# Centred node weights, hops that overlap by one body, and a bias moved from TensorE to POOL

## The diff under test

The four constants that the node rows take from a mean-free step (the columns of `wsC`, `b_self`, `a2`, `b2` and the rows of `ws2`) are centred once, so that every input of a norm has mean zero: the shift of the norm falls away for the nodes, and ScalarE scales only. The bias `b2` is no longer put into PSUM by one-row matmuls; POOL adds its centred row to `x3`. The hops run in one block, each begins one body before the last body of the one ahead has ended, in a shared body with its own order, and waits for that hop's table at its first load and gather. The tables of order of these hops and of the nodes are new; the extra bodies that the nodes need stand at the end.

```diff
     ("ln_bn", "bias"): {
-        "gather": (1, 1.64), "root_h": (1, 1.98), "scale_h": (1, 4.83), "biased": (4, 7.09), "turn": (1, 9.7),
...
+        "product": (3, 4.34), "root_h": (1, 7.04), "scale_h": (1, 7.32), "biased": (3, 7.91), "gather": (0, 9.09),
...
+HAND_ORDER = {
...
+                    rows_of = (wsC[:, :], row["L1_gnn_b_self"][:, :], row["L3_gnn_b2"][:, :], ws2[:, 0, :], ws2[:, 1, :])
+                    for k, x in enumerate(rows_of):
+                        last = dve.tensor_reduce(node_mean[:, k:k + 1], x, mybir.AxisListType.X, ALU.add)
...
+                    to = (wsC[:, :], bsC[:, :], b2C[:, :], ws2[:, 0, :], ws2[:, 1, :])
+                    for k, x in enumerate(rows_of):
+                        dve.tensor_scalar(to[k], x, node_mean[:, k:k + 1], None, ALU.subtract)
...
                 need(pool, Q(self.raw_read), u.done - 2)
-                hold(pool, Q)
+                if first(u.no) and self.after is not None:
+                    self.after.stored(pool)
+                hold(pool, S)
...
-                    last = act.activation(dst[:, j, :], src[:, j, :], ACT.Identity, bias=n_nm[p][:, at:at + 1],
-                                          scale=n_rs[p][:, at:at + 1])
...
+                    else:
+                        last = act.activation(dst[:, j, :], src[:, j, :], ACT.Copy, scale=n_rs[p][:, at:at + 1])
...
-                    pool.wait_ge(Q("a4_in"), u.done * 16)
+                    if self.edges:
+                        pool.wait_ge(Q("a4_in"), u.done * 16)
                     pool.wait_ge(Q("x3_done"), u.done)
-                    pool.tensor_tensor(n_x3b[:, 0:nt, :], n_x3[:, 0:nt, :], uh[:, 0:nt, :], ALU.add
+                    add = uh[:, 0:nt, :] if self.edges else over(b2C)
+                    pool.tensor_tensor(n_x3b[:, 0:nt, :], n_x3[:, 0:nt, :], add, ALU.add
                                        ).then_inc(Q("x3b_ready"), 1)
...
-                    for b in range(2):
-                        pe.matmul(psB0[:, b * GE:(b + 1) * GE], ones_mat[0:1, :], b2_wide[:, :], start=True, stop=False,
-                                  skip_group_check=True)
                     for j in range(UT):
                         for c in range(2):
                             last = pe.matmul(psB0[:, j * P:(j + 1) * P], n_hT[c][:, j, :], ws2[:, c, :],
-                                             start=False, stop=(c == 1), skip_group_check=True)
+                                             start=(c == 0), stop=(c == 1))
...
-                    need(act, Q("x3b_ready" if self.edges else "u3_ready"), u.done - 1)
+                    need(act, Q("x3b_ready"), u.done - 1)
...
+                    if not self.edges:
+                        dve.reciprocal(rs[:, :], n_sd[:, :]).then_inc(Q("scales"), 1)
+                        return
                     dve.reciprocal(rs[:, :], n_sd[:, :]).then_inc(Q("nodes_rs"), 1)
...
-                    if self.edges:
-                        dve.wait_ge(Q("x3b_ready"), u.done)
+                    dve.wait_ge(Q("x3b_ready"), u.done)
                     dve.wait_ge(Q("sage_done"), u.done)
...
+            def stretches():
+
+                start = 0
+                for n, seg in enumerate(segs):
+                    hop, hand = seg["hop"], n + 1 < len(segs)
+                    bodies = seg["bodies"] - hand - (n > 0)
+                    yield seg, start + (n > 0), bodies, [(hop, start, 1, 0)], seg["order"]
+                    start += seg["bodies"] - hand
+                    if hand:
+                        segs[n + 1]["hop"].after = hop
+                        before = start - seg["bodies"] + 1
+                        yield (None, start, 1, [(hop, before, 0.5, 0), (segs[n + 1]["hop"], start, 0.5, 10)],
+                               seg["hand_order"])
...
         lengths = [NU + max(at[0] for at in hop.plan.values()) for hop in chain]
-        spare = nodes.bodies - sum(lengths)
-        for k in range(len(lengths)):
-            lengths[k] += max(0, (spare + len(lengths) - 1 - k) // len(lengths))
...
-        segments(parts[0:3], more=True)
-        segments(parts[3:7])
+        lengths[-1] += max(0, nodes.bodies - sum(lengths) + len(lengths) - 1)
+        segments([segment(hop, nodes=nodes, bodies=length, order=NODE_ORDER[hop.front, hop.post],
+                          hand_order=HAND_ORDER[hop.front, hop.post]) for hop, length in zip(chain, lengths)])
```

More of the change, by code:

```diff
@@ L170 @@
+        "store": (3, 12.81), "turn": (2, 15.91), "new_x": (1, 19.33),
     },
     ("ln_self", "gelu"): {
[L172 to L175, removed]
+        "biased": (5, 0.83), "turn": (4, 2.86), "gather": (2, 3.89), "before_norm": (2, 4.07), "new_x": (3, 4.38),
@@ L176 @@
+        "gelu": (5, 7.31), "total": (4, 10.61), "root_h": (2, 10.89), "store_x": (3, 11.45), "scale_h": (2, 12.32),
+        "load": (0, 12.49), "self_turn": (1, 12.86), "store": (5, 13.74), "product": (4, 14.52), "scale_x": (3, 17.7),
+        "self_copy": (1, 19.09), "self_product": (1, 19.22),
     },
     ("weight", "gelu"): {
[L178 to L179 removed]
+        "weigh": (2, 3.59), "turn": (2, 7.62), "total": (2, 9.25), "gather": (1, 9.9), "gelu": (3, 13.06),
@@ L180 @@
+        "product": (2, 13.55), "store": (5, 14.84), "biased": (2, 18.47),
     },
     ("weight", "affine"): {
-        "biased": (2, 3.39), "gather": (0, 4.62), "shift": (2, 6.28), "weigh": (1, 6.95), "root_p": (2, 7.07),
-        "store": (2, 8.37), "turn": (1, 8.99), "total": (1, 14.26), "affine": (2, 16.81), "product": (1, 17.23),
+        "total": (1, 3.34), "weigh": (1, 4.79), "shift": (3, 6.32), "turn": (1, 7.75), "biased": (1, 9.51),
+        "store": (3, 14.33), "gather": (0, 14.92), "product": (1, 15.34), "root_p": (1, 16.15), "affine": (1, 17.08),
@@ L194 @@
+        "sage_turn": (0, 19.25),
     },
     "nodes": {
[5 rows of a table removed]
[3 rows of a table added]
+        "add0": (2, 12.17), "hidden1": (8, 13.06), "scale": (1, 15.78), "root": (1, 16.6), "second": (8, 17.09),
+        "dst_gather": (8, 17.19), "apply4": (10, 19.1), "dst_store": (10, 19.29), "load": (1, 19.41),
     },
@@ L213 @@
     ("ln_bn", "bias"): {
[L214 to L217, removed]
[4 rows of a table added]
     },
     ("ln_self", "gelu"): {
[4 rows of a table removed]
[4 rows of a table added]
     },
     ("weight", "gelu"): {
[4 rows of a table removed]
[3 rows of a table added]
+        "dst_gather": 17.19, "apply4": 19.1, "dst_store": 19.29, "load": 19.41,
     },
     ("weight", "affine"): {
[4 rows of a table removed]
[3 rows of a table added]
+        "dst_gather": 18.02, "apply4": 18.08, "second": 19.25, "dst_store": 19.81,
     },
     ("ln_add", "scale"): {
[3 rows of a table removed]
-        "dst_gather": 18.92, "second": 19.55, "copy0": 19.62, "load": 19.89,
[4 rows of a table added]
     },
     ("sage", "bias"): {
[3 rows of a table removed]
-        "dst_gather": 17.56, "apply4": 17.57, "scale": 19.88,
[3 rows of a table added]
+        "dst_store": 19.32, "second": 19.34, "scale": 19.89, "stats1": 19.98,
+    },
+}
+HAND_ORDER = {
+    ("ln_bn", "bias"): {
[4 rows of a table added]
+    },
+    ("ln_self", "gelu"): {
+        "store": 0.34, "turn3": 1.01, "apply3": 1.66, "sum2": 2.73, "turn0": 3.89, "hidden0": 4.1, "sum1": 4.12,
+        "hidden1": 5.9, "copy3": 6.88, "relu0": 7.16, "second": 8.64, "product0": 9.79, "relu1": 11.06,
+        "dst_gather": 13.94, "add0": 14.39, "root": 15.9, "scale": 16.01, "dst_store": 16.02, "add3": 16.99,
+        "sum3": 17.19, "stats1": 17.41, "load": 18.16, "apply4": 18.48, "copy0": 19.13,
+    },
+    ("weight", "gelu"): {
[3 rows of a table added]
+        "root": 18.52, "second": 19.02, "relu1": 19.11, "scale": 19.42, "sum1": 19.93,
+    },
+    ("weight", "affine"): {
[4 rows of a table added]
+    },
+    ("ln_add", "scale"): {
[4 rows of a table added]
+    },
+    ("sage", "bias"): {
[4 rows of a table added]
     },
@@ L338, in gnn_stack @@
         row_mean = sb("row_mean", [P, 2])
+        node_mean = sb("node_mean", [P, 6])
+        bsC = sb("bsC", [P, P])
+        b2C = sb("b2C", [P, P])
+        a2C = sb("a2C", [P, P])
         ws1 = sb("ws1", [P, 2 * P])
@@ L488, in _ @@
                     dve.wait_ge(S("col_means"), 1)
-                    dve.tensor_tensor(wsC[:, :], wsI[:, :], bank[5][:, 0:P], ALU.subtract)
+                    dve.tensor_tensor(wsC[:, :], wsI[:, :], bank[5][:, 0:P], ALU.subtract).then_inc(S("wsC_left"), 1)
+                    dve.wait_ge(S("wsC_left"), 1)
+                    rows_of = (wsC[:, :], row["L1_gnn_b_self"][:, :], row["L3_gnn_b2"][:, :], ws2[:, 0, :], ws2[:, 1, :])
+                    for k, x in enumerate(rows_of):
+                        last = dve.tensor_reduce(node_mean[:, k:k + 1], x, mybir.AxisListType.X, ALU.add)
+                    last.then_inc(S("node_sums"), 1)
+                    dve.wait_ge(S("node_sums"), 1)
+                    dve.tensor_scalar(node_mean[:, 0:5], node_mean[:, 0:5], 1.0 / P, None, ALU.mult
```

(151 more changed lines are left out.)

51 lines of the change are left out of this document (24 added, 27 removed), and 66 rows, old and new, of tables (HAND_ORDER, NODE_ORDER, PLAN).

## What the kernel has to compute

```python
x = _layernorm(x + L0(x, src, dst, edge_weight))      # three convolutions, batch norm
x = _layernorm(x + L1(x, src, dst))                   # x @ w_self.T + b_self + mean(h[src])
x = _layernorm(x + L2(x, src, dst))                   # four convolutions, gelu, own layernorm
x = _layernorm(x + L3(x, src, dst))                   # two SAGE layers, 128 -> 256 -> 128
return x
# a row without an edge into it:
#   u0 = x + c;                u1 = n0 @ (w_self.T + I) + b_self
#   u2 = n1 + a2;              u3 = n2 + relu(n2 @ w_self1 + b1) @ w_self2 + b2
#   with n_k the layernorm of u_k; the output is n_3
```

## The kernel as it stood

| | |
|---|---|
| median of three runs | 5126.48 us (5122.57 to 5126.98) |
| profiled execution | 5114.93 us, span 5113.1 us |
| PE / DVE / ACT / POOL busy | 69% / 72% / 52% / 60% |
| DMA | 634.43 MB, mean 124 GB/s |
| mean granted TensorE clock | 0.834 of full speed |

### Profiler output for the unedited kernel

One profiled execution on the slowest core, in us unless ns is written; L12 is line 12 of the kernel. 1 busy time (PEld: TensorE's weight loads), 2 busy tenths in 40 slices (PEclk: granted clock), 3 DMA queues, 4 the chain that ended last, 5 costly groups with the idle time before them and its releaser, 6 DMA issues. The chain is left out here.

```text
span 5113.1 us, 65771 instructions
## 1 busy us (share of the span) xinstructions
PE 3507.5 (69%) x18160; PEld 2604.2 (51%) x18160; DVE 3669.7 (72%) x6762; ACT 2657.7 (52%) x5630; POOL 3054.7 (60%) x2734
## 2 busy tenths in 40 slices
PE   0884444434437778787877887666787999958876
PEld 0332443333435556665665665555566566536654
DVE  7885545545579979987776877898888455458884
ACT  0001545545525558876776875444777444425554
POOL 0763757767676636636756766665775444416665
PEclk9997666656568789998888898777888999979988
DMA  3321323433344535543333432222555333235552
GB/s 121 106 92 32 103 91 118 128 100 125 121 147 168 168 118 172 184 138 109 123 119 98 134 125 79 93 93 89 182 192 171 102 106 105 93 109 182 181 170 77
DMA packets 238513, 634.43 MB, mean 124 GB/s; under 512 B 60749, under 2 KB 91306, under 8 KB 237409
## 3 DMA queue, kind: packets, MB, share of 16 engines
q1 hardware_dynamic: 152920, 477.53, 26.3%
q0 software_dynamic: 81536, 152.95, 11.1%
q10 hardware_dynamic: 3856, 1.64, 0.1%
HBM read 374.85 MB, written 258.59 MB: 124 GB/s over the span
## 5 line engine op out<-in xcount | busy, mean ns | idle before, releaser
L905 POOL DMA_INDIRECT raw<-tab_z,slot_idx x588 | 684.6, 1164 | 284.9 <-issue 172.6
L794 DVE BATCH_NORM_STATS2 n_st<-n_u 128x6 f32<-128x256 f32 x1960 | 694.8, 418 | 29.3 <-POOL n_u L1399 8.9
L905 POOL DMA_INDIRECT raw<-tab_g,slot_idx x588 | 586.7, 998 | 197.8 <-issue 171.3
L859 PE MATMUL wide<-w_L_gnn_W,agg 128*128 128x128 f32 x2352 | 439.9, 364 | 263.8 <-DVE agg L1230 256.6
L859 PEld LDWEIGHTS wide<-w_L_gnn_W,agg 128*128 128x128 f32 x2352 | 418.4, 274 | 306.5 <-DVE agg L1230 262.2
L1399 POOL TENSOR_TENSOR n_u<-n_xin,c_row 128x1024 f32<-128x1024 f32 x98 | 230.7, 2354 | 548.0 <-PE wide L853 545.3
L1320 ACT ACTIVATE n_x<-n_u,n_nm,n_rs 128x128 f32<-128x128 f32 x980 | 390.0, 480 | 191.6 <-DVE n_nm L1596 180.8
L1230 DVE TENSOR_TENSOR_SCAN agg<-same,agg,wide 128x1024 f32<-128x1024 f32 (+1 forms) x192 | 440.0, 2292 | 67.6 <-PE wide L1041 50.2
L1493 PEld LDWEIGHTS wide<-ws,n_hT 128*128 128x128 f32 x3136 | 442.8, 229 | 79.1 <-issue 79.1
L1482 PE MATMUL wide<-n_x3T,ws 128*128 128x512 f32 x784 | 410.0, 656 | 89.8 <-ACT n_x3T L1540 86.8
L1493 PE MATMUL wide<-ws,n_hT 128*128 128x128 f32 x3136 | 461.4, 317 | 0.0
(11 more groups left out here) (241 smaller groups left out, 8384.7 us busy)
## 6 DMA issues: line engine op xcount, KB each, us to landing
xinh<-xs_x SPq DMA_DIRECT2D x120, 512.0 KB, 5.0
n_xin<-in_x_dram SPq DMA_DIRECT2D x98, 512.0 KB
out_dram<-n_out SPq DMA_DIRECT2D x98, 512.0 KB
tab_z<-outr SPq DMA_DIRECT2D x72, 512.0 KB
xs_x<-xnew SPq DMA_DIRECT2D x72, 512.0 KB, 3.0
tab_a<-outr SPq DMA_DIRECT2D x72, 512.0 KB, 2.7
tab_g<-outr SPq DMA_DIRECT2D x72, 512.0 KB, 2.7
xinh<-tab_a SPq DMA_DIRECT2D x48, 512.0 KB, 3.9
```

The costliest lines, as they stand in the source:

```text
L794: return dve.bn_stats(st[:, pair, :], src[:, j:j + 2, :].rearrange("p t f -> p f t"))
L859: last = pe.matmul(dst[:, j * P:(j + 1) * P], lhs[:, j, :], rhs, start=True, stop=True)
L905: pool.indirect_dma_start(out=raw[p][:, j, :], out_offset=None, in_=self.table, in_offset=bass.IndirectOffsetOnAxis(ap=column(self.idx, u. ...
```

## Measured

New time over old: 0.9869, so faster.

The changed kernel takes 5057.27 us (5055.47 to 5058.32), the kernel before 5124.52 us beside it; the ratio is 0.9869, 95% interval 0.9852 to 0.9886. It is 67 us faster, where 103 us were forecast.

What follows compares the result with a forecast made beforehand. Bounds by hop: VectorE first, no engine alone in the middle, TensorE last. Gains of 27, 28, 55 and 35 us against costs of 25, 12 and 5 net about 103 us: 5126 to 5023 us, 8 in 10 between 4930 and 5115.

Steps and rivals of the forecast that it cites:

- the bias in the last hop: Last hop, bound by TensorE: one-row matmuls removed, some 13 units times 2.03 us, a gain of 27 us.
- the price of POOL's addition: Node units beside the hops: the new POOL addition stands late before the sum that needs it, some 25 us lost.
- the two hops that VectorE fills: The two VectorE-bound hops: shift of the norm removed, some 27 units times 1.04 us, a gain of 28 us.
- the others: Four other hops, about 55 units: half of TensorE's 2.03 us a unit counted, a gain of 55 us.
- ScalarE's 1.8 us of wait a unit: Node units beside the hops: ScalarE waits for the shift of the norm, 152.9 us in 84 units.
- the 55 us: Four other hops: one-row matmuls removed from TensorE, half of 2.03 us in about 55 units.
- POOL at 95.01 of 128 us: Three stretches of the hops: POOL busy 62.28 to 95.01 of 128 us, before one more addition of 2.36 us a unit.
- Six handovers: Between hops: overlapping bodies and dropping the barrier after the third hop, an estimated 6 us each, a gain of 35 us.
- The rival named: All hops, orders replaced: in-order engines behind waits, 1 us in each of 206 bodies, about 5150 us; slower 0.14.

## Review

### Why the prediction came out on the right side, and which steps failed

Main cause: centring. It takes away the shift of the nodes' norms, a small VectorE operation, once a node unit. In h7, the hop with additions of its own on POOL, this operation waited for POOL and held up ScalarE. With all hops in one block, centring alone brought the kernel before from 5110.18 down to 5061.27 us (beside it only the place of the wait for a finished hop's table differs); the complete change takes 5057.27. Of the 51 us between the profiled executions of the first two, 32 lie in h7, where 14 such operations had taken 49.0 us in place of about 0.2 us each, and ScalarE had waited 108.4 us for them against 59.7 us afterwards. The other 19 us are spread over the other hops. This second part shows by itself where the bias is on POOL already, in the orders of the kernel before: there the shift met POOL's additions in h7 once only, and taking it out, with nothing else changed, still brought 5097.11 down to 5063.61 us. Part of it is likely ScalarE's cheaper instruction (388 in place of 480 ns, 16 a node unit), which no run separated from the shift.

- "Faster, about 103 us": faster is right, 67 us, and the time lies in the range. Two terms came near (the bias in the last hop, the price of POOL's addition), three did not, and that the total still came out within the range is in part luck.
- The centring was priced as 1.04 us a unit in the two hops that VectorE fills, 28 us. The step that failed is the use of a mean of two kinds: the operation takes 0.19 us alone and up to 5.24 us behind POOL. In the two hops priced it took 2.7 and 3.2 us in all, and centring moved them by 1.4 and 5.4 us. The price lay in h7, which the sum had among "the others". ScalarE's 1.8 us of wait a unit stood in the prediction, as a fact without a term. Which hop pays depends on the orders: with the shift put back into the changed kernel, 5121.65 us, h7 did not grow (437.2 to 434.8 us), but h8 did (399.1 to 431.0 us).
- The bias was to bring 27 us in the last hop and half of TensorE's 2.03 us a unit in four others, 55 us. Moved to POOL on top of centring, in the orders of the kernel before, it brought nothing (5061.27 to 5063.61 us). What follows the last hop's first gather did get 33 us shorter in the profiled executions, most of it behind that hop's last gather (647.7 to 620.7 us). The step that failed is the 55 us: those four hops got 34 us longer together (1596.9 to 1631.0 us). TensorE did not set their length. In h6 POOL did: a body holds half of its new addition, 1.3 us, and went from 12.77 to 13.84 us, with 223.9 us of POOL's work and 51 us of gaps between its gathers in 275 us; for the other three hops this is not shown. The sum had some 25 us for that addition, but as a wait of VectorE's sum. Without centring, in one block, the bias on POOL brought 5110.18 to 5097.11 us, 13 us.
- POOL at 95.01 of 128 us was read as room. The step missed the 0.3 us between its gathers, which are not counted as busy: in h6 of the changed kernel 225.5 us of work and 51.1 us of such gaps fill 275 us.
- Six handovers were to give 35 us. With the overlap undone the kernel took 5057.30 us: nothing. The barrier that went too is worth 0.9989 (0.9978 to 1.0001), though POOL had stood still for 20.8 us at it. All orders, lags and the overlap together account for 5063.61 to 5057.27 us, within the intervals.
- The rival named (new orders put waits before in-order engines) was a real one. Centred and with the bias on TensorE, the kernel takes 5061.27 us in the old orders and 5140.02 us in the new ones with overlap. The new orders suit only the complete set, and why they lose 79 us without POOL's addition stays open.

In the kernel before, a shift of 0.19 us stood for 5.24 us, until two POOL additions of 2.35 and 2.34 us had ended. The Trainium skill, page "SBUF — State Buffer", section "Who interferes with whom", has a rule for such a meeting: a VectorE instruction with two SBUF inputs contends with a GpSimd instruction that reads SBUF, and issue order decides which of the two blocks. The trace agrees that the two contend. It differs on the order: the shift is shown as started 0.55 us ahead of the first addition, and it is the one that waits, for both. It also shows the other side: in the changed kernel VectorE's additions with both inputs in SBUF rose from 1225 to 1548 and 1573 ns in the mean (with centring alone, without POOL's new addition, both took 1225), while the one that reads PSUM and SBUF stayed, 1225 ns before and 1218 ns after:

```profile
L1606 DVE TENSOR_TENSOR n_u<-wide,n_x 128x1024 f32<-128x1024 f32 x82 | 100.4, 1225 | 277.6 <-PE wide L1493 267.6 <-PEq L39 9.5
...
L1669 DVE TENSOR_TENSOR n_u<-wide,n_x3b 128x1024 f32<-128x1024 f32 x86 | 104.7, 1218 | 95.3 <-PE wide L1554 71.9 <-POOL n_x3b L1471 22.6 <-ACT n_out L1383 0.8
```

### What to carry to other kernels

Before a small operation is priced by the mean of its group, split it by stage: a mean of 1040 ns for 128x32 elements hides 0.19 and 5.24 us, and most of the long ones stood in one hop, where ScalarE waited for them. In a software pipeline with tuned orders, undoing one part of a change measures the fit of the orders to the rest (here losses of 64 and 83 us against a whole gain of 67); add single parts to the old orders as well before a part is credited. An engine that issues many transfers can be full before its busy share says so: in h6 of the changed kernel POOL had no time left at 225.5 us busy of 275.

### What the runs showed of the hardware that was not expected

- A VectorE operation of 0.19 us was held for 5.24 us by two POOL additions in a row, although it is shown as started 0.55 us ahead of the first; one that started 0.22 us behind the first was held for 2.17 us, until the first ended.
- ScalarE scales a 128x128 tile by a column in 388 ns (`Copy`), and in 480 ns when a bias column is added (`Identity`).
- The one-row matmuls of the node units, each with an output of 128x512, cost 91 us as dead work, of which the last hop and the end hold 54. 14 units of 2.03 us explain about 28 us there; the mean granted clock in that hop was 0.96 in place of 1.00 of full speed, and this was not tried apart.
